# Writing the bf16 copy of W2 in the first two token tiles instead of one

### What does this kernel compute?

```python
h = _layernorm(x) * (1 + ca) + sa
x = x + ga * _L0_attn_ref(h, ...)       # FFT filter along E, 24 bits corrected, projected back
h = _layernorm(x) * (1 + cb) + sb
# _L0_ffn_ref(h): top-8 routed part plus a dense part
static = gelu(h @ W1.T) @ W2.T          # E = 1024, hidden 4096
x = x + gb * (static + dyn)
```

### Which lines change?

Tile 0 stores only slots 0 and 1 of each group. In tile 1, slots 2 and 3 are loaded from the f32 W2 once more, with the cast, and SyncE stores those; each store stands in SyncE's order before the transpose of the same `w`. In the last tile, W1 pairs 14 and 15 come after the third W2 group (`w = 2`). TensorE's waits on the slabs follow suit.

```diff
+NS0 = 2
...
             for w in range(4):
                 if t == 0:
-                    for l in range(4 * w, 4 * w + 4):
-                        w2_store(sp, l)
+                    for i in range(NS0):
+                        w2_store(sp, w, i)
                 elif w:
-                    for l in range(4 * w, 4 * w + 4):
-                        w2_load(sp, 16 * t + l)
+                    for i in range(NS0 if t == 1 else 4):
+                        w2_load(sp, t, w, i)
+                if t == 1:
+                    for i in range(NS0, 4):
+                        w2_store(sp, w, i)
                 if w == 1 and 0 < t and t + 1 < NT:
                     h2_transpose(sp, t + 1)
...
                 if w == 3 and 0 < t and t + 2 < NT:
                     h1_transpose(sp, t + 2)
             if t + 1 < NT:
-                for l in range(4):
-                    w2_load(sp, 16 * (t + 1) + l)
+                for i in range(NS0 if t == 0 else 4):
+                    w2_load(sp, t + 1, 0, i)
...
-    def w2_store(sp, l):
-        sp.wait_ge(S[f"w2c{l % 4}"], 16 * (l // 4 + 1))
-        sp.dma_start(out=AP(w2s_h, 256 * E * l, [[2 * E, 128], [1, 2 * E]]),
-                     in_=w2r[:, l % 4, :, :].rearrange("p a b -> p (a b)")).then_inc(S[f"w2s{l % 4}"], 16)
-
-    def w2_load(sp, k):
-        l = k % 16
-        sp.wait_ge(S["w2_free"], k - 3)
-        if k < 20:
-            sp.wait_ge(S[f"w2s{l % 4}"], 64)
-        sp.dma_start(out=w2r[:, k % 4, :, :].rearrange("p a b -> p (a b)"),
-                     in_=AP(w2s_h, 256 * E * l, [[2 * E, 128], [1, 2 * E]])).then_inc(S[f"w2_d{k % 4}"], 16)
+    def w2_store(sp, w, i):
+        sp.wait_ge(S[f"w2c{i}"], 16 * (w + 1 + 4 * (i >= NS0)))
+        sp.dma_start(out=AP(w2s_h, 256 * E * (4 * w + i), [[2 * E, 128], [1, 2 * E]]),
+                     in_=w2r[:, i, :, :].rearrange("p a b -> p (a b)")).then_inc(S[f"w2s{i}"], 16)
+
+    def w2_load(sp, t, w, i):
+        sp.wait_ge(S["w2_free"], 16 * t + 4 * w + i - 3)
+        if w == 0 and t == 1 + (i >= NS0):
+            sp.wait_ge(S[f"w2s{i}"], 64)
+        sp.dma_start(out=w2r[:, i, :, :].rearrange("p a b -> p (a b)"),
+                     in_=AP(w2s_h, 256 * E * (4 * w + i), [[2 * E, 128], [1, 2 * E]])).then_inc(S[f"w2_d{i}"], 16)
...
-        for l in range(4, 16):
-            w2_cast_load(pool, l)
+        for w in range(1, 4):
+            for i in range(4):
+                w2_cast_load(pool, 0, w, i)
+        for i in range(NS0, 4):
+            w2_cast_load(pool, 1, 0, i)
         for t in range(1, NT):
             out_store(pool, t - 1)
             if t + 2 < NT:
                 x_load(pool, t + 2)
+            if t == 1:
+                for w in range(1, 4):
+                    for i in range(NS0, 4):
+                        w2_cast_load(pool, 1, w, i)
...
-    def w2_cast_load(pool, l):
-        if l == 0:
+    def w2_cast_load(pool, t, w, i):
+        if t == 0 and w == 0:
             pool.wait_ge(S["wm_used"], 24)
-        if l >= 4:
-            pool.wait_ge(S["w2_free"], l - 3)
-            pool.wait_ge(S[f"w2s{l % 4}"], 16 * (l // 4))
-        pool.dma_start(out=w2r[:, l % 4, :, :].rearrange("p a b -> p (a b)"), in_=w2h[l]).then_inc(S[f"w2c{l % 4}"], 16)
+        else:
+            pool.wait_ge(S["w2_free"], 16 * t + 4 * w + i - 3)
+        if w and t == (i >= NS0):
+            pool.wait_ge(S[f"w2s{i}"], 16 * w)
+        pool.dma_start(out=w2r[:, i, :, :].rearrange("p a b -> p (a b)"), in_=w2h[4 * w + i]).then_inc(S[f"w2c{i}"], 16)
...
-            for p in range(12, 16):
+            for p in range(12, 16 if nxt else 14):
                 pe_w1(pe, t, p)
             if nxt:
                 pe_route(pe, n, 0)
             pe_w2(pe, t, 2)
+            if not nxt:
+                pe_w1(pe, t, 14)
+                pe_w1(pe, t, 15)
             if nxt:
                 pe_route(pe, n, 1)
                 pe_w2(pe, t, 3)
```

More of the change, by code:

```diff
@@ L310, in gpsimd_program @@
         x_load(pool, 1)
-        for l in range(4):
-            w2_cast_load(pool, l)
+        for i in range(4):
+            w2_cast_load(pool, 0, 0, i)
         pool.wait_ge(S["sacol_mm"], 1)
@@ L674, in pe_w2 @@
         for i in range(*part):
-            k = 16 * t + 4 * w + i
-            if t == 0:
-                pe.wait_ge(S[f"w2c{k % 4}"], 16 * (k // 4 + 1))
+            late = int(i >= NS0)
+            if t <= late:
+                pe.wait_ge(S[f"w2c{i}"], 16 * (4 * t + w + 1))
             else:
-                pe.wait_ge(S[f"w2_d{k % 4}"], 16 * (k // 4 - 3))
+                pe.wait_ge(S[f"w2_d{i}"], 16 * (4 * (t - late - 1) + w + 1))
             for j in range(2):
@@ L683, in pe_w2 @@
                         mm = pe.matmul(bout[g][h], hid[:, w % 2, 2 * i + j, 128 * g:128 * (g + 1)],
-                                       w2r[:, k % 4, j, 512 * h:512 * (h + 1)],
+                                       w2r[:, i, j, 512 * h:512 * (h + 1)],
                                        start=(w == 0 and i == 0 and j == 0), stop=False)
@@ L690, in pe_last @@
         for i in range(4):
-            pe.wait_ge(S[f"w2_d{i}"], 16 * (4 * t))
+            pe.wait_ge(S[f"w2_d{i}"], 16 * (4 * (t - (i >= NS0))))
         for g in range(2):
```

### What does the profiler show before the change?

How to read it: one execution, slowest core, us unless ns; L and a number is a source line. 1 busy time by engine, 2 the same in 40 slices (tenths; PEclk the granted TensorE clock), 3 DMA queues, 4 the chain that set the end, 5 groups by cost and what they waited for, 6 DMA issues and landing times.

```text
span 1351.1 us, 21620 instructions; the slowest of 8 cores (1343.1 to 1351.1 us)
## 1 busy us (share of the span) xinstructions
PE 1291.3 (96%) x7692; PEld 745.9 (55%) x7789; DVE 762.7 (56%) x1749; ACT 313.4 (23%) x465; POOL 50.8 (4%) x98
## 2 busy tenths in 40 slices
PE   7997878899999999999999999999999999999997
PEld 1222534565656566666656565656666666656573
DVE  2526277655565657575656555665757475656401
ACT  1211252412213121313121222213121312121220
POOL 1011001000000000000000000000000000000000
PEclk9988899999999999999999999999999999999998
DMA  8999999547575664747475748566574746472642
GB/s 288 302 232 199 204 208 199 175 120 211 133 205 146 161 184 126 183 142 193 109 229 141 204 133 234 133 182 170 143 172 140 185 132 198 104 215 95 211 142 100
DMA packets 129243, 235.87 MB, mean 175 GB/s; under 512 B 80387, under 2 KB 80695, under 8 KB 124658
## 3 DMA queue, kind: packets, MB, share of 16 engines
q1 hardware_dynamic: 114992, 180.73, 46.6%
q0 software_dynamic: 13248, 53.16, 17.8%
q10 hardware_dynamic: 898, 0.59, 0.3%
HBM read 211.05 MB, written 25.24 MB: 175 GB/s over the span
## 4 chain that ended last, share of the span: by engine, by line
PE 85%; DMA 9%; DVE 2%; issue 1%; ACT 1%; DVEq 1%; SPq 0%; POOL 0%; ACTq 0%; POOLq 0%
PE ps L663 30%; PE ps L683 29%; PE ps L545 6%; DMA w2r<-W2T 5%; PE ps L640 4%; PE ps L713 4%; PE ps L637 3%; DMA w2bf_scr<-w2r 3%; PE ps L608 2%; PE ps L605 2%; DMA w2r<-w2bf_scr 1%; PE ps L580 1%; PE ps L609 1%; PE ps L606 1%; PE ps L696 1%
## 5 line engine op out<-in xcount | busy, mean ns | idle before, releaser
L683 PE MATMUL ps<-w2r,hid 128*128 128x512 bf16 x1996 | 446.9, 381 | 17.8 <-DMA w2r<-W2T 16.3
L663 PE MATMUL ps<-h2t,w1t 128*128 128x256 bf16 x4096 | 462.0, 273 | 1.4 <-ACT h2t L1172 1.3
L663 PEld LDWEIGHTS ps<-h2t,w1t 128*128 128x128 bf16 x4096 | 396.8, 98 | 61.7 <-issue 9.0
L683 PEld LDWEIGHTS ps<-w2r,hid 128*128 128x128 bf16 x2016 | 195.8, 98 | 256.0 <-issue 30.5
L1289 ACT ACTIVATE hid<-ps 128x512 bf16<-128x512 f32 x256 | 152.7, 597 | 402.4 <-PE ps L663 402.1
L842 DVE TENSOR_TENSOR tmp<-ps,qsb 128x512 f32<-128x512 f32 x32 | 22.1, 692 | 167.3 <-ACT qsb L1265 167.3
L816 DVE TENSOR_SCALAR h1t<-h1t,sacol 128x256 bf16<-128x256 bf16 x128 | 34.3, 342 | 132.3 <-DMA h1t<-xnb 114.4
L789 DVE BATCH_NORM_STATS2 st<-xs 128x6 f32<-128x512 f32 x128 | 79.1, 681 | 12.5 <-DMA xs<-x 7.9
L1271 ACT ACTIVATE hls<-ps 128x512 f32<-128x512 f32 x32 | 19.1, 597 | 203.7 <-PE ps L640 199.9
L640 PE MATMUL ps<-ut,h2t 128*128 128x512 bf16 x255 | 60.4, 379 | 0.1
L637 PE MATMUL ps<-wgc,h2t 128*128 128x512 bf16 x226 | 56.4, 379 | 3.6 <-ACT h2t L1172 2.0
(11 more groups left out here) (212 smaller groups left out, 904.9 us busy)
## 6 DMA issues: line engine op xcount, KB each, us to landing
w2r<-w2bf_scr SPq DMA_DIRECT2D x240, 512.0 KB, 5.5
xs<-x POOLq DMA_DIRECT2D x32, 512.0 KB, 7.5
out<-xs POOLq DMA_DIRECT2D x30, 512.0 KB, 3.0
w2r<-wmod SPq DMA_DIRECT2D x12, 1024.0 KB, 8.8
xs<-wmod SPq DMA_DIRECT2D x12, 1024.0 KB, 9.8
w1t<-W1T POOLq DMA_DIRECT2D x8, 1024.0 KB, 45.8
w2r<-W2T POOLq DMA_DIRECT2D x16, 512.0 KB, 17.2
w2bf_scr<-w2r SPq DMA_DIRECT2D x16, 512.0 KB, 9.0
```

The source lines that it names most:

```text
L663: mm = pe.matmul(psap[:, 2 + p % 2, T * j:T * (j + 1)], w1t[:, grp, c, o:o + 128], h2t[:, t % 2, c, :], start=(c == 0), stop=(c == 7))
L683: mm = pe.matmul(bout[g][h], hid[:, w % 2, 2 * i + j, 128 * g:128 * (g + 1)], w2r[:, k % 4, j, 512 * h:512 * (h + 1)], start=(w == 0 and i ...
```

### How fast was the old version?

| what | value |
|---|---|
| median of 3 runs | 1351.32 us (1351.0 to 1352.39) |
| the profiled execution, its time / span | 1352.19 us / 1351.1 us |
| TensorE busy | 1291.3 us (96% of the span) |
| W1 matmuls (L663), busy, count | 462.0 us, 4096 |
| W2 matmuls (L683), idle before them for the f32 slabs | 16.3 us |
| of which before the second group of tile 0 | 8.6 us |
| final group (L696), idle before it for its slab | 5.7 us |
| f32 slab load, median from issue to landing | 17.2 us |
| store of a slab to the copy, the same | 9.0 us |
| load of a slab from the copy, the same | 5.5 us |

### What was expected?

TensorE, 96% busy, was taken to bound the kernel, so only its waits counted. The terms -2.5 - 3.5 + 7.5 + 1.7 summed to +3.2 us, forecasting 1354.5 us, range 1347.5 to 1360.

### What happened to the run time?

Run time went up by 0.68%.

The changed kernel took 1361.34 us, the median of 4 runs (1359.37 to 1361.76), against 1351.86 us before: a ratio of 1.0068, 95% interval 1.0052 to 1.0084. It is slower by 9.5 us. The profiled execution took 1361.3 us and its slowest core, core 0, spans 1360.3 us.

What follows compares the result with a forecast made beforehand.

Steps and rivals of the forecast that it cites:

- Tile 0: Start of kernel: without stores, slots 2 and 3 refill sooner; most of the second W2 group's 8.6 us wait goes, 2.5 us gained.
- Last tile: End of kernel: two W1 pairs, 32 matmuls or 3.6 us, cover the final slab's 5.38 us load; 3.5 us gained.
- Tile 1, the `h1` transposes behind the last stores: Fourth W2 group: SyncE's store waits for the f32 load, so the transpose goes out about 328.5; lat starts 7.5 us late.
- +1.7 us of clock: After tile 1's wait: 16 W2 matmuls take 5.30 us instead of 3.61 at a lowered clock, 1.7 us lost.
- The mis-sized term: Tile 1's `h1` transpose: 7.2 us from issue to VectorE, 3.6 us more for VectorE; issued about 328.5, lat near 340.
- The f32 load and its store: Tile 1, fourth group: slots free at 317 and 318.9, load 9.03 us at best, second lands near 328, then the store.

### Why was the prediction right in its direction and wrong in its size?

The prediction was slower by about 3 us, 1354.5 us with a range of 1347.5 to 1360; the changed kernel was slower by 9.5 us, 1361.3 us. The direction held by luck, because the main cause stood nowhere in the sum: with that cause taken out and all that the prediction had counted left in place, the kernel took 1351.8 us, no more than the kernel before.

The main cause: in tile 1 the two f32 loads that refill slots 2 and 3 for the third W2 group are issued within 2 us of the DMA transposes of `h2`, which the router matmuls of the next tile read. Both run on the same DMA engines. The transposes landed after 7.1 to 16.0 us (medians of the cores) instead of 2.8, and on four of the eight cores TensorE stood 3.8 to 9.9 us before the router matmuls that need them, then, on the slowest core, ran on at a granted clock of 0.56, near the lower of its two levels (1.2 GHz of 2.4). With the traffic of these two loads cut to a sixteenth and every order and wait kept, the kernel took 1351.8 us: 9.5 us of its time. With the loads only held back until the transposes had landed, it took 1355.6 us. With two plain bf16 loads in their place it took 1352.3 us, so what matters is that the loads read f32 and cast it; whether the double size or the cast does it was not tried apart.

What the DMA view of core 0 shows: almost alone, the transposes' 2,122 packets took 37.5% of 16 engines for 7 us, 0.020 us a packet. Beside the f32 loads 2,142 packets of the same queue took 42.4% for 15 us, 0.048 us a packet, while 288 packets of the loads took 53.9%. The two queues together kept the engines busy for 96.3% of that time, moving only 113 GB/s. The Trainium skill, DMA: Bandwidth & Descriptors, section "Queues, rings and completion order", says that each engine goes round the queues that have work, a packet at a time; the trace agrees in that both queues hold the engines in the same stretch, but it doesn't show in what order the packets went, so why the transposes lose so much stays open. In the same page of the Trainium skill, the section "Rules for kernel authors" has "A transpose next to ordinary DMAs needs nothing"; that stands in a row on corrupted data, and as to time the traces here show 2.8 against 7.1 to 16.0 us.

Point by point:

- Tile 0, predicted -2.5 us: without half the stores, slots refill sooner, but VectorE's router preparation soon limits TensorE. The mechanism was right, the size too large: TensorE's waits for f32 slabs in tile 0 fell from 16.3 to 8.9 us between the slowest cores of the two traces, those of the second group from 8.6 to 4.3 us, and a new wait of 3.9 us for VectorE, with slow matmuls behind it, took much of that back. The gain is about 1 us: with the traffic of four f32 loads of tile 1 cut to a sixteenth the kernel took 1345.2 us, and the kernel before with the W1 pairs alone moved 1346.2 us, which the intervals don't separate; over all traced cores tile 0 took 84.4 us with two stores a group and 85.5 us with four.
- Last tile, predicted -3.5 us: two W1 pairs cover the load of the final slab. Right, but too small by 1.7 us: alone it took the kernel from 1351.4 to 1346.2 us, by 5.2 us. The term counted the wait alone (4.3 to 5.7 us before, 1.4 to 2.1 us left). The idle time had also lowered the clock to 0.57 for the group behind it, and 8 matmuls took 3.57 us where they take 1.89.
- Tile 1, the `h1` transposes behind the last stores, predicted +7.5 us and +1.7 us of clock. The mechanism was right and the wait too large. TensorE waited 3.1 to 3.8 us for `uv` on the eight cores, and tile 2, where the lowered clock shows, took 1.1 to 2.7 us more than before; by the runs both together cost 6.6 us (1351.8 to 1345.2 us, when the f32 loads that delay those stores were made small too). The mis-sized term is the transpose: it was priced at 7.2 us from issue to VectorE, as it took before, and at 11.5 us to `pe_lat`. Issued later, it landed in 3.1 to 3.6 us (4.8 to 6.3 us before), and `pe_lat` started 8.4 us after its issue on the slowest core. Why it landed faster there isn't shown. The f32 load and its store took another 1 us less than priced.
- The step that failed is the one before it in time. The prediction followed the f32 loads only as something SyncE waits for in the fourth group, and so put the cost of the third group's loads at nothing. It did not ask what these loads meet in flight, although core 0 of the trace before has the `h2` transposes issued at 302.2 us, with the last slots of the second group coming free within 2 us of it. That term, 9.5 us, was missing.

The sum as measured, from 1351.4: -5.2 (W1 pairs), -0.9 (tile 0, within the noise), +6.6 (`uv`), +9.5 (`h2` transposes) makes 1361.4 us. Each term is the difference of two measured times, so that the sum closes is no further proof. The trace of core 0 bears it out: 12.8 us more in tile 1, of which 6.6 are the wait for `h2t`, 3.4 the wait for `uv` and 2.3 slow matmuls behind the first, and 5.1 us less at the end.

The order "stores ahead of the transposes" looked like the fault and was not the main one. With the `h1` transposes put back ahead of the stores, the kernel took 1363.1 us: they then met the f32 loads of the fourth group, which took 16.5 us to land on the slowest core, and TensorE waited 8.2 us for a slab there. The store order served, unseen, to keep a transpose and a load apart.

### What carries over to other kernels?

When a change moves a large load to another time, list what else is in flight at the moment of its release, not only who waits for its result: here the load and the transposes were issued within 2 us of each other on every core. A time to landing read from a row holds for the traffic of that row; ask whether the transfer ran alone (the DMA share of its stretch says so) before it is used elsewhere, in either direction. Here waits of 3.4 to 6.6 us on a busy TensorE cost their length and then a stretch at a lower clock, so price both when one is removed or made.

### What did the runs show of the hardware that was not expected?

DMA transposes and f32 loads with a cast cost each other more than their sum. Almost alone, the two transposes landed in 2.7 us, and their packets took 42 us of engine time (37.5% of 16 engines for 7 us). The two f32 loads of the fourth group, beside plain loads and stores (core 0, 328 to 339 us), landed in 7.7 us and took 98 us (55.6% for 11 us). Together they landed in 13.1 and 9.7 us and took 231 us (96.3% for 15 us), against 140 us apart, with 113 GB/s moved. Two plain bf16 loads in the same place left the transposes at 4.6 to 5.8 us.

The loss fell on one core of a pair. In the four runs of the changed kernel the spans of cores 0 and 1, 2 and 3, 4 and 5, 6 and 7 differ by more than 4 us in 15 of the 16 pairs (by up to 15.4 us), against 9 of 60 pairs in 15 runs of the kernel before (by up to 7.7 us), sometimes the even core and sometimes the odd one being slower; in the profiled execution the even cores' transposes landed in 10.1 to 16.0 us and the odd ones' in 7.1 to 7.7 us. The spans carry more than this: core 4 had the longer landing, yet core 5 ended later. The Trainium skill, HBM Reference, says in its opening section that the off-chip memory is shared between pairs of NeuronCores; the runs fit a pair that shares something, and none of them shows what.
